# Four marks of one tile each, and a first-layer update that works on turned sums with folded weights

**Trace summary.** The page is one execution under the profiler, slowest core; times in us unless marked ns, Lnnn a source line. Parts: engine busy times, 40 slices in busy tenths (PEclk is TensorE's granted clock), DMA queues, the critical chain, the costliest instruction groups (busy, mean ns, idle before and its releaser), DMA issues. The chain is left out here.

```text
span 6812.1 us, 95612 instructions
## 1 busy us (share of the span) xinstructions
PE 5002.8 (73%) x29085; PEld 3398.1 (50%) x29089; DVE 3115.2 (46%) x7292; ACT 1793.3 (26%) x4343; POOL 2469.1 (36%) x2473
## 2 busy tenths in 40 slices
PE   2557767777777777777798999999999987434333
PEld 1435556666665666666544444444444444333333
DVE  6889976666664666666565212112111123111111
ACT  2019973444443444444201001001011012000000
POOL 0000006777773777777100000000000002777776
PEclk7569998999999999999899999999999998555555
DMA  2019984444443444444483553553544524111112
GB/s 78 1 51 328 328 275 133 129 121 125 124 121 86 129 129 124 124 122 121 143 305 130 193 194 133 193 193 131 193 168 158 193 83 170 50 50 51 50 49 55
DMA packets 416540, 942.73 MB, mean 138 GB/s; under 512 B 61857, under 2 KB 272982, under 8 KB 406230
## 3 DMA queue, kind: packets, MB, share of 16 engines
q1 hardware_dynamic: 312150, 672.91, 29.1%
q0 software_dynamic: 104192, 267.02, 14.6%
HBM read 735.13 MB, written 204.56 MB: 138 GB/s over the span
## 5 line engine op out<-in xcount | busy, mean ns | idle before, releaser
L1799 POOL DMA_INDIRECT ring<-rows,stage x1632 | 1648.9, 1010 | 1138.3 <-ACT stage L1846 641.8
L1677 POOL DMA_INDIRECT ring<-rows,stage x808 | 810.0, 1003 | 2711.4 <-ACT stage L1661 2465.5
L1324 PE MATMUL ps<-strip,trans_part 128*128 128x512 f16 (+1 forms) x8232 | 1606.5, 356 | 23.3 <-DVE trans_part L1241 23.3
L1871 PE MATMUL ps<-here,spread 128*128 x3264 | 938.7, 411 | 578.2 <-DVE spread L1810 273.0
L1324 PEld LDWEIGHTS ps<-strip,trans_part 128*128 128x128 bf16 x8232 | 756.4, 98 | 928.2 <-issue 77.4
L1871 PEld LDWEIGHTS ps<-here,spread 128*128 128x128 f32 x3264 | 564.1, 193 | 694.3 <-issue 649.1
L1829 DVE TENSOR_TENSOR ring<-ring,ps 128x512 f32<-128x512 f32 x816 | 561.0, 687 | 710.9 <-PE ps L1871 506.3
L1728 PE MATMUL ps<-ring,mark 128*128 128x128 f32 x1616 | 414.9, 438 | 630.1 <-DMA ring<-rows,stage 628.5
L1728 PEld LDWEIGHTS ps<-ring,mark 128*128 128x128 f32 x1616 | 357.2, 326 | 687.7 <-issue 687.7
L1889 PE MATMUL ps<-ring,mark 128*128 128x128 f32 x3264 | 686.1, 297 | 0.0
L1233 DVE TENSOR_TENSOR trans<-ps,be 128x512 f32<-128x512 f32 x96 | 66.4, 691 | 1186.4 <-PE ps L1314 1186.4
(11 more groups left out here) (332 smaller groups left out, 5099.7 us busy)
## 6 DMA issues: line engine op xcount, KB each, us to landing
strip<-adj SPq DMA_DIRECT2D x392, 800.0 KB, 4.3
adj<-piece SPq DMA_DIRECT2D x120, 640.0 KB, 4.0
locs<-loc_rows SPq DMA_DIRECT2D x420, 128.0 KB, 3.1
ahead<-ahead_piece SPq DMA_DIRECT2D x125, 320.0 KB, 4.1
back<-back_piece SPq DMA_DIRECT2D x125, 320.0 KB, 4.5
sheet<-ahead SPq DMA_DIRECT2D x25, 1600.0 KB, 7.4
sheet<-back SPq DMA_DIRECT2D x25, 1600.0 KB, 7.9
ring<-rows,stage POOLq DMA_INDIRECT x2440, 2.5
```

Source lines behind the costliest of these rows:

```text
L1324: last = eng.matmul(k.ps[:, b, 0:cols], part[:, (step * NW + w) % TABLES, m, t * D:(t + 1) * D], strip[:, at % RING, c0:c0 + cols], start= ...
L1677: eng.indirect_dma_start(ring[:, t, :], None, rows, bass.IndirectOffsetOnAxis(stage[:, t:t + 1], 0)).then_inc(s_full[q], 16)
L1799: eng.indirect_dma_start(ring[:, t, :], None, rows, bass.IndirectOffsetOnAxis(stage[:, t:t + 1], 0)).then_inc(s_full[q], 16)
L1871: last = eng.matmul(hid[:, j, :], spread[:, q, t * P:(t + 1) * P], here[:, bass.ds(cols[t] * 2, W2)], start=True, stop=True)
```

**Timings so far.**

| what | value |
|---|---|
| median of 3 runs | 6815.64 us (6807.79 to 6815.68) |
| the profiled execution | 6813.98 us, span 6812.1 us |
| busy shares of the span | PE 73%, VectorE 46%, ScalarE 26%, GpSimd 36% |
| gathers of attention, L1799 | 1632, mean 1010 ns, median 946 ns |
| gathers of the last pass, L1677 | 808, mean 1003 ns, median 944 ns |
| marks of attention, L1821 | 408 of 128x512, mean 679 ns |
| marks of the last pass, L1688 | 202 of 128x512, mean 705 ns |
| wait of VectorE for the spread product (L1829 for L1871), 1100 to 2100 us | 231.3 us, 289 times |
| wait of VectorE for a gather (L1829), same stretch | 93.0 us, 88 times |

**Computes.**

```python
global_repr = relu(mean(x) @ glb_W + glb_b)
h = x
for _ in range(2):
    e = concat([h[src], h[dst]])
    messages = relu(e @ msg_W1 + msg_b1) @ msg_W2 + msg_b2
    att = sigmoid(relu(e @ att_W1 + att_b1) @ att_W2 + att_b2)
    aggregated = segment_sum(messages * att, dst)
    new_h = relu(concat([h, aggregated]) @ upd_W1 + upd_b1) @ upd_W2 + upd_b2
    h = new_h + h + global_repr
...
agg = segment_sum((x @ W[rel])[src] * deg_inv[dst], dst)     # fourth layer
```

**Change tried.** The mark of a quad is four operations with a scalar column in place of one with two broadcast operands, in both passes. In the first layer the product swaps mark and messages, so that the sums come out with features on partitions. The message matrix and its bias are multiplied into the update's first matrix once; the update is four products a bank (state, sums, attention sums on a diagonal, output), and VectorE adds the result to the turned state in place. The next norm takes that state through transposes.

```diff
@@ last_pass and attention_pass, vector
-  eng.scalar_tensor_tensor(mark[:, q, :, :], k.tile_no[:, 0:P].unsqueeze(1).to_broadcast([P, QUAD, P]), 0.0,
-                           words[:, bass.ds(at, QUAD), D_LOC].unsqueeze(2).to_broadcast([P, QUAD, P]),
-                           ALU.add, ALU.is_equal).then_inc(s_mark, 1)
+  for j in range(QUAD):
+      last = eng.tensor_scalar(mark[:, q, j, :], k.tile_no[:, 0:P], words[:, bass.ds(at + j, 1), D_LOC], None,
+                               ALU.is_equal)
+  last.then_inc(s_mark, 1)
@@ attention_pass, tensor
-  eng.matmul(k.psf[:, bass.ds(now[j], D)], mark[:, q, j, :], ring[:, q * QUAD + j, 0:D],
+  eng.matmul(k.psf[:, bass.ds(now[j], P)], ring[:, q * QUAD + j, 0:D], mark[:, q, j, :],
@@ layer0, once: tensor (ScalarE evicts turned_w and folded)
+  eng.transpose(k.ps[:, 1, 0:D], f.w2[:, :], k.ident[:, :])
+  eng.transpose(k.ps[:, 1, D:2 * D], f.b2[:, :], k.ident[:, :]).then_inc(s_tr, 1)
+  eng.wait_ge(s_turned, 1)
+  for i in range(2):
+      last = eng.matmul(k.ps[:, 2, i * D:(i + 1) * D], turned_w[:, i, :], f.u1[:, 1, :], start=True, stop=True)
+  last.then_inc(s_fold, 1)
@@ layer0, each step
-  accumulated(k, agg, (att_sum[:, :], k.deg[:, :]))
-  update0(k, agg, aggT, zT, att_sum, f.w2, f.b2, f.u1, f.c1, f.u2, glob)
+  renew(k, inner, f, folded, glob)
@@ renew, vector
+  def diagonal(b):
+      ...
+      eng.tensor_tensor(diag[:, b % 2, 0:n], k.ident (broadcast), att_sum[:, w0:w0 + wn] (broadcast), ALU.mult)
+  eng.tensor_copy(att_sum[:, :], counted[:, :, 0]).then_inc(s_col, 1)
+  eng.tensor_copy(k.deg[:, :], counted[:, :, 1]).then_inc(s_col, 1)
+  eng.wait_ge(s_col, 2)
+  diagonal(0)
+  diagonal(1)
+  for b, c0, n, _, _ in every:
+      eng.wait_ge(s_out, b + 1)
+      eng.scalar_tensor_tensor(k.hT[:, c0:c0 + n], k.ps[:, b, 0:n], glob[:, 0:1], k.hT[:, c0:c0 + n],
+                               ALU.add, ALU.add).then_inc(s_hT, 1)
+      if b + 2 < NB:
+          diagonal(b + 2)
@@ renew, scalar
+  for b in range(AHEAD):                                   # 3; keep(b) copies bank b to aggT
+      keep(b)
+  for b, c0, n, _, _ in every:
+      eng.wait_ge(s_hid, b + 1)
+      eng.activation(zT[:, c0:c0 + n], k.ps[:, b, 0:n], ACT.Relu, bias=f.c1[:, 0:1]).then_inc(s_z, 1)
+      if b + AHEAD < NB:
+          keep(b + AHEAD)
@@ renew, tensor
+  def hidden(b):
+      eng.wait_ge(s_copy, b + 1)
+      eng.matmul(k.ps[:, b, 0:n], f.u1[:, 0, :], k.hT[:, c0:c0 + n], start=True, stop=False)
+      eng.matmul(k.ps[:, b, 0:n], folded[:, 0, :], aggT[:, c0:c0 + n], start=False, stop=False)
+      eng.wait_ge(s_diag, b + 1)
+      eng.matmul(k.ps[:, b, 0:n], folded[:, 1, :], diag[:, b % 2, 0:n], start=False, stop=True).then_inc(s_hid, 1)
+  hidden(0)
+  for b, c0, n, _, _ in every:
+      if b + 1 < NB:
+          hidden(b + 1)
+      eng.wait_ge(s_z, b + 1)
+      eng.matmul(k.ps[:, b, 0:n], f.u2[:, :], zT[:, c0:c0 + n], start=True, stop=True).then_inc(s_out, 1)
@@ build
-  normalise(k, add=k.h)
+  normalise(k, add=k.hT)
```

More of the change, by code:

```diff
@@ L1436, in vector @@
                     c.step(eng.tensor_tensor(x, x, k.ps[:, b, 0:n].rearrange("p (w d) -> p w d", d=D), ALU.add))
-                elif add is k.h:
-                    c.step(eng.tensor_tensor(x, x, h, ALU.add))
                 c.step(eng.tensor_reduce(m, x, AX.X, ALU.add))
@@ L1820, in body @@
                     eng.wait_ge(s_done, g + 1)
-                    eng.scalar_tensor_tensor(mark[:, q, :, :], k.tile_no[:, 0:P].unsqueeze(1).to_broadcast([P, QUAD, P]), 0.0,
-                                             words[:, bass.ds(at, QUAD), D_LOC].unsqueeze(2).to_broadcast([P, QUAD, P]),
-                                             ALU.add, ALU.is_equal).then_inc(s_mark, 1)
+                    for j in range(QUAD):
+                        last_mark = eng.tensor_scalar(mark[:, q, j, :], k.tile_no[:, 0:P], words[:, bass.ds(at + j, 1), D_LOC], None,
+                                                      ALU.is_equal)
+                    last_mark.then_inc(s_mark, 1)
                     eng.wait_ge(s_full[q], i * (16 * QUAD) + 16 * QUAD)
@@ L1908, in attention_pass @@
     k.end_phase()
[L1911 to L1929, removed]
 class First:
@@ L1939, in __init__ @@
         self.u1, self.u2 = sb("u1", [P, 2, D]), sb("u2", [P, D])
-        self.c1, self.c2 = sb("c1", [P, 1]), sb("c2", [P, D])
-        self.wg, self.bg = sb("wg", [P, D]), sb("bg", [P, D])
+        self.c1, self.c2 = sb("c1", [P, 1]), sb("c2", [P, 1])
+        self.wg, self.bg = sb("wg", [P, D]), sb("bg", [P, 1])
         self.w_att, self.b_att = sb("w_att", [P, D]), sb("b_att", [P, 1])
@@ L1955, in first_weights @@
             (f.u1[:, :, :], a[L + "upd_W1"].rearrange("(s p) d -> p s d", p=P)), (f.u2[:, :], a[L + "upd_W2"]),
-            (f.c1[:, :], a[L + "upd_b1"]), (f.c2[:, :], wide("upd_b2")),
-            (f.wg[:, :], a[L + "glb_W"]), (f.bg[:, :], wide("glb_b")),
+            (f.c1[:, :], a[L + "upd_b1"]), (f.c2[:, :], a[L + "upd_b2"]),
+            (f.wg[:, :], a[L + "glb_W"]), (f.bg[:, :], a[L + "glb_b"]),
             (f.w_att[:, :], a[L + "att_W2"].partition_broadcast(P)), (f.b_att[:, :], wide("att_b2"))]
@@ L1968, in layer0 @@
         sb = lambda name, shape, dt=F32: k.sb(name, shape, dt, own)
-        glob = sb("glob", [P, D])
+        glob = sb("glob", [P, 1])
         here = sb("here", [P, NW, 2 * D])
-        mean_wide = sb("mean_wide", [P, P])
-        att_sum = sb("att_sum", [P, NW])
         mean = sb("mean", [P, 1])
+        turned_w, folded = sb("turned_w", [P, 2, D]), sb("folded", [P, 2, D])
         rows = nc.dram_tensor("rows0", [NP, 2 * D], F32, kind="Internal").ap()
         s_dve, s_mean, s_g = k.sem("s_dve"), k.sem("s_mean"), k.sem("s_g")
+        s_tr, s_turned, s_fold, s_folded = k.sem("s_tr"), k.sem("s_ev"), k.sem("s_pe"), k.sem("s_copy")
         with nc.Block() as block:
@@ L1982, in _ @@
                 c.step(eng.tensor_reduce(mean[:, :], k.hT[:, 0:N], AX.X, ALU.add))
-                c.step(eng.tensor_scalar(mean[:, :], mean[:, :], 1.0 / N, None, ALU.mult))
-                eng.tensor_scalar(mean_wide[:, :], k.ones[:, 0:P], mean[:, 0:1], None, ALU.mult).then_inc(s_mean, 1)
+                eng.tensor_scalar(mean[:, :], mean[:, :], 1.0 / N, None, ALU.mult).then_inc(s_mean, 1)
                 c.step(k.gates1.add(eng))
@@ L1987, in _ @@
                 eng.wait_ge(s_g, 1)
-                c.step(eng.tensor_tensor(glob[:, :], k.ps[:, 0, 0:D], f.bg[:, :], ALU.add))
-                c.step(eng.scalar_tensor_tensor(glob[:, :], glob[:, :], 0.0, f.c2[:, :], ALU.max, ALU.add))
+                c.step(eng.tensor_scalar(glob[:, :], k.ps[:, 0, 0:1], f.bg[:, 0:1], 0.0, ALU.add, ALU.max))
+                c.step(eng.tensor_tensor(glob[:, :], glob[:, :], f.c2[:, :], ALU.add))
+            @block.scalar
+            def _(eng):
+                eng.wait_ge(s_tr, 1)
+                eng.activation(turned_w[:, :, :], k.ps[:, 1, 0:2 * D].rearrange("p (i d) -> p i d", i=2), ACT.Copy).then_inc(s_turned, 1)
+                eng.wait_ge(s_fold, 1)
+                eng.activation(folded[:, :, :], k.ps[:, 2, 0:2 * D].rearrange("p (i d) -> p i d", i=2), ACT.Copy).then_inc(s_folded, 1)
+                eng.wait_ge(s_folded, 1)
             @block.tensor
             def _(eng):
+                eng.transpose(k.ps[:, 1, 0:D], f.w2[:, :], k.ident[:, :])
[4 more added lines that the diff above has]
+                last.then_inc(s_fold, 1)
                 eng.wait_ge(s_mean, 1)
-                eng.matmul(k.ps[:, 0, 0:D], mean_wide[:, :], f.wg[:, :], start=True, stop=True).then_inc(s_g, 1)
+                eng.matmul(k.ps[:, 0, 0:1], f.wg[:, :], mean[:, 0:1], start=True, stop=True).then_inc(s_g, 1)
         k.end_phase()
@@ L2003, in layer0, with renew, _, keep @@
             with ExitStack() as inner:
-                agg = k.sb("agg", [P, NW, D], F32, inner)
-                aggT, zT = k.sb("aggT", [P, NP], F32, inner), k.sb("zT", [P, NP], F32, inner)
-                accumulated(k, agg, (att_sum[:, :], k.deg[:, :]))
-                update0(k, agg, aggT, zT, att_sum, f.w2, f.b2, f.u1, f.c1, f.u2, glob)
+                renew(k, inner, f, folded, glob)
     k.first_layer.close()
     k.rel = k.sb("rel", [P, T16, D])
-def update0(k, agg, aggT, zT, att_sum, w2, b2, u1, c1, u2, glob):
-    S = {n: (k.sem(f"s_pe_{n}"), k.sem(f"s_ev_{n}")) for n in "ABCDEF"}
-    s_dve = k.sem("s_dve")
-    with k.nc.Block() as block:
+def renew(k, own, f, folded, glob):
+    sb = lambda name, shape: k.sb(name, shape, F32, own)
+    aggT, zT, diag, att_sum = sb("aggT", [P, NP]), sb("zT", [P, NP]), sb("diag", [P, 2, BANK]), sb("att_sum", [P, NW])
+    s_col, s_copy, s_diag, s_hid, s_z, s_out, s_hT = (k.sem(x) for x in ("s_col", "s_copy", "s_diag", "s_pe", "s_z", "s_mm", "s_hT"))
+    every = list(banks())
+    counted = k.psf[:, COL:COL + 2 * NW].rearrange("p (w i) -> p w i", i=2)
+    AHEAD = 3
+    with k.nc.Block() as block:
+        @block.vector
+        def _(eng):
```

(19 more changed lines are left out.)

**After the run.** New time over old: 0.9758, so faster.

The kernel after took 6650.81 us (median of 8 runs, 6648.77 to 6654.49), the kernel before 6815.66 us beside it (8 runs, 6791.31 to 6836.11): a ratio of 0.9758 with a 95% interval of 0.9742 to 0.9773, about 165 us less. The profiled execution after took 6653.86 us, its span is 6652.1 us, 160.0 us less than the span before. The granted clock of TensorE is 0.877 after and 0.876 before over the whole span.

A forecast was written before the change was run, and what follows sets the result against it. GpSimd, issuing indirect transfers back to back, was taken to bound both kinds of pass. From 6815.6 us it took off 122 for the marks and 30 for the updates: 6663.6, predicted as 6664 us, range 6615 to 6755.

The forecast's parts named there:

- The size of the loss: Attention and last pass: held transfers cost about 104 and 48 us; 0.2 us saved in each of 610 quads, 122 us.
- That slower marks cost nothing: VectorE in both passes: a quad's marks take some 0.85 us for 0.67, in attention mostly hidden in its idle time.
- Why the gather stood still: Both passes: the mark reads two SBUF operands for 0.67 us; a transfer seems to stand still until it is through.
- The update: Update behind each attention pass: 40.2 us falls to about 25.5, 15 us less, twice: 30 us.
- the 4 us: Update: start and drain, added to 21.5 us of products.
- The other side: Both passes: short marks each hold up a transfer again, 122 us lost against 30 won, 6908 us; chance of slower 0.07.

The follow-up runs named there:

- update alone: The kernel after with the marks of before (one operation with two broadcast operands a quad): 6781.89 us, ratio 0.9951.
- marks alone: The kernel before with only its marks changed, to four short operations a quad in both passes: 6676.15 us, ratio 0.9798.

**Why the prediction was right.**

**The main cause of the measured outcome** is that GpSimd's gathers no longer stand still behind long marks of VectorE (a mark says which edge of a quad goes to which node). In both kinds of pass GpSimd issues gathers with only 0.30 us of issue between two, so that what holds one lengthens the pass. Taken over the whole trace, the gathers that started while a mark ran were 142.9 us longer in sum than so many median gathers before the change, and 3.2 us after it. With the four short marks put alone into the kernel before, it took 6676.15 us for 6811.9 us, 135.8 us less, and its gathers were busy for 135.6 us less. The whole change brought 165 us; the marks are some five sixths of it, the update most of the rest.

**The size of the loss.** The prediction read the loss from a gather of 1.36 us beside one of 0.95 us and from the gap between mean and median, 152 us in all, and counted 0.2 us saved in each of 610 quads, 122 us. In the traces attention gained 43.3 + 43.1 us over 408 quads (0.21 us each) and the last pass 46.5 us over 202 (0.23 us each). That step was right, a little small. It was some 11 us short while the update was put 4.5 us too high, so that the two misses cancel in part.

**That slower marks cost nothing.** The prediction said that four short operations take VectorE longer, some 0.85 us a quad for 0.67, and that its wait for TensorE's product hides most of that. In the kernel after, the four take 0.87 us in attention and 1.00 us in the last pass (medians), and the marks' sum rose from 418.8 to 567.9 us while the time fell. A kernel whose marks took 298.0 us in all was 40.0 us slower than the kernel after; it wrote one long operation a quad with a scalar column, and so marked all four tiles by the first one's words.

**Why the gather stood still.** The prediction hung this on two things together, that the mark reads two SBUF tensors and that it lasts 0.67 us, and took the transfer to stand still until the mark is through. The traces bear out the last, with two tensors and with one. A gather that started 0.14 us into a two-tensor mark had 0.53 us of it left and took 0.41 us longer (1.36 us for 0.95). One that started 0.19 us into a one-tensor mark had 0.30 us left and took 0.17 us longer (1.11 us for 0.94). Each lost what was left of the mark less some 0.12 us, so a held gather loses by the length of the mark, and a second tensor isn't needed to hold it. What the second tensor changes is which gathers are held. In the last pass, a gather that started 0.04 to 0.08 us after a long mark was held in 50 of 59 cases with two tensors, and in none of 60 with one.

So either remedy alone would have taken most of the loss away. In the last pass, where hardly any other operation of VectorE runs beside the gathers, those that started while a mark ran lost 47.6 us before. With four short marks of two tensors they lost 7.8 us, with one long mark of one tensor (0.49 us for 0.69) 7.4 us, and with four short marks of one tensor 1.2 us. The long mark of one tensor is shorter too, so its 7.4 us isn't the operand's part alone.

The Trainium skill, page "SBUF — State Buffer", section "Who interferes with whom", says that GpSimd and VectorE share a pair of SBUF ports, that VectorE contends for it in its two-port fast modes, or with two SBUF inputs against a GpSimd instruction that reads SBUF, and that whoever comes first keeps it for the whole instruction while the other waits. The runs agree in that both kinds of long mark held gathers, and to the mark's end; in which mode the one-tensor mark ran, no run shows. They do not show that a gather keeps VectorE out for its whole length: when a gather started 0.08 us after a one-tensor mark, it was the mark that took longer, and by 0.05 us only (0.54 us for 0.49).

The page also infers that two SBUF inputs do not stop the writing of descriptors. The traces do not speak against it, for what a two-tensor operation holds is the beginning of a gather. In the kernel before, 839 dot products (two tensors, 0.29 us) started 0.3 to 0.9 us into a gather, and no such gather took longer than 0.96 us. None of these dot products took longer than usual either, whereas the spread (one tensor of 128x512, from which TensorE spreads the destination rows over the edges) took 0.63 us for 0.49 in the median when it started 0.5 to 0.6 us into a gather. What GpSimd does in either part of a gather, no run shows. The gather ahead of the one of 1.36 us has both kinds beside it:

```profile
1707.97 0.95 POOL L1799 DMA_INDIRECT ring<-rows,stage  x1 [0.30 <-issue]
1708.23 0.28 DVE L1834 SCALAR_TENSOR_TENSOR ring<-ring,w_att 128x128 f32<-128x128 f32 x1
1708.44 0.72 DVE L1810 TENSOR_SCALAR spread<-locs,lane 128x512 f32<-128x512 bf16 x1
```

**The update.** The prediction counted 21.5 us of products (four a bank, 0.86 us each) and 4 us of start and drain, 25.5 us for 40.2, 30 us less for both steps. The update took 27.5 and 27.35 us, so 25.5 us were won in the traces. The step that was off is the 4 us, which measured 6. The first bank's three products took about 4.4 us (2085.93 to 2090.30 us) where three at full rate take 2.6: after a gap of about 2 us in TensorE's work the granted clock, still 1.00 until 2086 us, fell to 0.50 from 2088 to 2090 us (1.2 GHz, the lower of its two levels), and from 2091 us on it was 1.00 (2.4 GHz). At the end TensorE waited 0.60 us for the last diagonal.

**The other side.** The slower outcome, 122 us lost, would have needed each short mark to hold a gather again. In the kernel after they hardly do: gathers that started while one ran lost 3.2 us in all. With four short marks of two tensors it can be seen, and that kernel took 18.5 us more than the kernel after.

**What to carry to other kernels.**

Where GpSimd issues transfers back to back, compare the mean of a transfer with its median: where fewer than half of them are held, the gap times the count is what something holds, and the timeline beside the longest transfers shows which instruction. Cut that instruction into short ones even if the sum grows, as long as its engine has time to spare; here 149 us more of VectorE's work went with 135.5 us less of GpSimd's. When a run changes one operation, count the held transfers by the operation they started beside before putting a change of the mean down to it: with one long mark of one tensor, 28.4 of the 37.8 us lay beside operations that nobody had changed. Fold and turn products in a short phase only after pricing its first bank at the lower clock.

**What the runs showed that was not expected.**

The long marks of two tensors also went with an uncertain time. The kernels with one two-tensor mark a quad spread over 45 us (before, 6791.31 to 6836.11, 8 runs) and 35 us (update alone, 6760.48 to 6795.39, 8 runs); those with short marks over 6 us (after, 8 runs), 7 us (marks alone, 4 runs) and 8 us (two tensors, 4 runs), and the one with a long mark of one tensor over 5 us (4 runs). Whether a gather is held hangs on less than 0.1 us between the two starts, which may be why; that is not shown.

A sum of VectorE with one tensor from SBUF and one from PSUM held nothing: in the kernel with four short two-tensor marks a gather that started 0.45 us into a sum of 0.69 us took 0.95 us, and none of the 457 gathers that started inside such a sum took longer than 0.96 us. So length alone does not hold a gather.

```profile
1707.39 0.69 DVE L1831 TENSOR_TENSOR ring<-ring,ps 128x512 f32<-128x512 f32 x1 [0.47 <-PE ps L1873]
1707.84 0.95 POOL L1799 DMA_INDIRECT ring<-rows,stage  x1 [0.30 <-issue]
```
